# Cross network on one core: layer 2 in an order of its own, gathers regrouped, the dense network one piece per chunk

## The edit

Layer 2 gets operations of its own: F4 and F5 plain, P4 to P6 with lows on GpSimd, D4 to D6 with lows on VectorE. It has as many tiles of each kind as before. A plain operation of three tiles now stands first in both VectorE's and TensorE's order. Six of a chunk's ten gathers are issued between GpSimd's last low of layer 1 and its first of layer 2 (four before), none between P4 and P5, one before P6 and one behind it. The dense network's seven pieces are spread over seven chunks, one in each, on TensorE ahead of layer 0's last operation. ScalarE's order follows.

```diff
@@ -51,12 +51,14 @@
 
 P1, D1, P2, F1 = Op("pool", 0, 0, 3), Op("dve", 0, 3, 2), Op("pool", 0, 5, 3), Op("plain", 0, 8, 2)
 D2, P3, D3, F2 = Op("dve", 1, 0, 2), Op("pool", 1, 2, 3), Op("dve", 1, 5, 2), Op("plain", 1, 7, 3)
+F4, P4, D4, D5 = Op("plain", 0, 0, 3), Op("pool", 0, 3, 3), Op("dve", 0, 6, 2), Op("dve", 0, 8, 2)
+P5, P6, D6, F5 = Op("pool", 1, 0, 3), Op("pool", 1, 3, 3), Op("dve", 1, 6, 2), Op("plain", 1, 8, 2)
 D0 = Op("dve", 0, 0, 2)
 FA, FB, FC = Op("plain", 0, 2, 2), Op("plain", 0, 4, 2), Op("plain", 0, 6, 1)
 L0_UV = {D0: (1, 1), FA: (0, 0), FB: (0, 2), FC: (1, 3)}
 
-PRODUCTS = ((D0, FA, FB, FC), (P1, D1, P2, F1, D2, P3, D3, F2), (P1, D1, P2, F1, D2, P3, D3, F2))
-MATMULS = ((FA, FB, FC, D0), (D1, P1, F1, P2, D2, F2, D3, P3), (D1, P1, F1, P2, D2, F2, D3, P3))
+PRODUCTS = ((D0, FA, FB, FC), (P1, D1, P2, F1, D2, P3, D3, F2), (F4, P4, D4, P5, D5, P6, D6, F5))
+MATMULS = ((FA, FB, FC, D0), (D1, P1, F1, P2, D2, F2, D3, P3), (F4, D4, P4, D5, P5, F5, D6, P6))
 SPLITS = [sum(op.tiles for op in ops if op.kind != "plain") for ops in PRODUCTS]
 PLAINS = [sum(op.tiles for op in ops if op.kind == "plain") for ops in PRODUCTS]
 SPLIT_AT = (0, SPLITS[0], SPLITS[0] + SPLITS[1])
@@ -208,8 +210,12 @@
         w0b = flat(zs[0:ROWS0, 1])[:, 0:(SPLITS[0] + PLAINS[0]) * S]
         MLP = [(wt1, "wt1"), (wt1d[:], "wt1d"), (wt2, "wt2"), (wt3[:], "wt3"), (bt1[:], "bt1"), (bt2[:], "bt2"),
                (dense, "dense")]
-        MLP_STEP = {BATCH_CHUNKS * (m + 1) + 1: m for m in range(BATCHES - 1)}
         PIECES = T1 + T2 + 1
+        MLP_AT = {BATCH_CHUNKS * (m + 1) + 1 + piece: (m, piece) for m in range(BATCHES - 1) for piece in range(PIECES)}
+
+        def pieces_before(c):
+
+            return sum(step < c for step in MLP_AT)
 
         @block.sync
         def _(sp):
@@ -308,12 +314,12 @@
                 low(1, c, P2)
                 gather(c + 3, range(1, 2))
                 low(1, c, P3)
-                gather(c + 3, range(2, 6))
-                low(2, c, P1)
-                gather(c + 3, range(6, 8))
-                low(2, c, P2)
-                gather(c + 3, range(8, 10))
-                low(2, c, P3)
+                gather(c + 3, range(2, 8))
+                low(2, c, P4)
+                low(2, c, P5)
+                gather(c + 3, range(8, 9))
+                low(2, c, P6)
+                gather(c + 3, range(9, 10))
 
         @block.vector
         def _(dve):
@@ -371,18 +377,31 @@
                 product(0, c, FC)
                 low(0, c, D0)
 
-            def layer12(layer, c):
-                product(layer, c, P1)
-                product(layer, c, D1)
-                product(layer, c, P2)
-                low(layer, c, D1)
-                product(layer, c, F1)
-                product(layer, c, D2)
-                product(layer, c, P3)
-                low(layer, c, D2)
-                product(layer, c, D3)
-                product(layer, c, F2)
-                low(layer, c, D3)
+            def layer1(c):
+                product(1, c, P1)
+                product(1, c, D1)
+                product(1, c, P2)
+                low(1, c, D1)
+                product(1, c, F1)
+                product(1, c, D2)
+                product(1, c, P3)
+                low(1, c, D2)
+                product(1, c, D3)
+                product(1, c, F2)
+                low(1, c, D3)
+
+            def layer2(c):
+                product(2, c, F4)
+                product(2, c, P4)
+                product(2, c, D4)
+                product(2, c, P5)
+                low(2, c, D4)
+                product(2, c, D5)
+                product(2, c, P6)
+                low(2, c, D5)
+                product(2, c, D6)
+                product(2, c, F5)
+                low(2, c, D6)
 
             def sums(c):
                 m, k = c // BATCH_CHUNKS % 2, c % BATCH_CHUNKS
@@ -396,14 +415,14 @@
             dve.wait_ge(w_low, 3)
             layer0(0)
             for c in range(CHUNKS):
-                layer12(1, c)
+                layer1(c)
                 if c + 1 < CHUNKS:
                     layer0(c + 1)
                 if c >= 1:
                     if c // BATCH_CHUNKS >= 2 and c % BATCH_CHUNKS == 1:
                         dve.wait_ge(mlp_done, PIECES * (c // BATCH_CHUNKS - 2) + T1)
                     sums(c - 1)
-                layer12(2, c)
+                layer2(c)
             sums(CHUNKS - 1)
 
         @block.tensor
@@ -450,11 +469,11 @@
                 if m == 0 and piece == 0:
                     pe.wait_ge(mlp_loaded, 16 * len(MLP))
                 if piece == 0:
-                    pe.wait_ge(xt_copied, min(BATCH_CHUNKS * (m + 1) + 4, CHUNKS))
                     pe.wait_ge(r01_summed, BATCH_CHUNKS * (m + 1))
                     pe.wait_ge(r2_summed, BATCH_CHUNKS * (m + 1))
-                else:
+                if m + piece > 0:
                     pe.wait_ge(mlp_copied, PIECES * m + piece)
+
                 if piece < T1:
                     cols = slice(piece * P, (piece + 1) * P)
                     nc.tensor.matmul(out, wt1d[:, cols], dense[:, m * NB:(m + 1) * NB], start=True, stop=False)
@@ -482,23 +501,21 @@
             pe.wait_ge(wp_loaded[1], 16)
             pe.wait_ge(wp_loaded[2], 16)
             for c in range(CHUNKS):
-                m = MLP_STEP.get(c)
                 matmuls(1, c, D1)
                 if c + 2 < CHUNKS:
-                    if c - 1 in MLP_STEP:
-                        pe.wait_ge(mlp_copied, PIECES * (MLP_STEP[c - 1] + 1))
+                    if pieces_before(c) > 0:
+                        pe.wait_ge(mlp_copied, pieces_before(c))
                     transpose(c + 2)
-                for i, op in enumerate((P1, F1, P2, D2, F2, D3)):
+                for op in (P1, F1, P2, D2, F2, D3, P3):
                     matmuls(1, c, op)
-                    if m is not None:
-                        mlp(m, i)
-                matmuls(1, c, P3)
                 if c + 1 < CHUNKS:
                     matmuls(0, c + 1, FA)
-                    if m is not None:
-                        mlp(m, PIECES - 1)
                     matmuls(0, c + 1, FB)
                     matmuls(0, c + 1, FC)
+                if c in MLP_AT:
+                    pe.wait_ge(xt_copied, min(c + 3, CHUNKS))
+                    mlp(*MLP_AT[c])
+                if c + 1 < CHUNKS:
                     matmuls(0, c + 1, D0)
                 for op in MATMULS[2]:
                     matmuls(2, c, op)
@@ -616,41 +632,30 @@
                     out2(c - 1)
                 if c + 2 < CHUNKS:
                     copy_xt(c + 2)
-                if m is not None:
-                    mlp(m, 0)
                 high(1, c, D2)
-                if m is not None:
-                    mlp(m, 1)
                 high(1, c, P3)
-                if m is not None:
-                    mlp(m, 2)
                 high(1, c, D3)
-                if m is not None:
-                    mlp(m, 3)
-                    mlp(m, 4)
                 if c + 1 < CHUNKS:
                     high(0, c + 1, D0)
-                if m is not None:
-                    mlp(m, 5)
                 src = accumulated(1, c)
                 maps_straight(2, c, src, H)
                 maps_turned(2, c, src, H, range(Q))
-                high(2, c, P1)
                 relu(r01[low_rows, c % 2, :], src, low_rows, 1).then_inc(acc_copied, 1)
-                if m is not None:
-                    mlp(m, 6)
-                high(2, c, D1)
-                high(2, c, P2)
+                high(2, c, P4)
+                high(2, c, D4)
+                if c in MLP_AT:
+                    mlp(*MLP_AT[c])
+                high(2, c, P5)
                 if c + 1 < CHUNKS:
                     src = accumulated(0, c + 1)
                     maps_straight(1, c + 1, src, 0)
-                high(2, c, D2)
-                high(2, c, P3)
+                high(2, c, D5)
+                high(2, c, P6)
                 if c + 1 < CHUNKS:
-                    maps_turned(1, c + 1, src, 0, range(0, 2))
-                high(2, c, D3)
+                    maps_turned(1, c + 1, src, 0, range(0, 1))
+                high(2, c, D6)
                 if c + 1 < CHUNKS:
-                    maps_turned(1, c + 1, src, 0, range(2, Q))
+                    maps_turned(1, c + 1, src, 0, range(1, Q))
                     direct0(c + 1).then_inc(acc_copied, 1)
             out2(CHUNKS - 1)
             for piece in range(PIECES):
```

## The program it belongs to

```python
e = jnp.stack([tbl_f[ids[:, f]] for f in range(39)], axis=1)         # 1024 x 39 x 16
h = e
for i in range(3):                                                   # S = 128
    Fk = h.shape[1]                                                  # 39, then 64, 64
    out = relu(einsum('bfd,bgd,fgs->bsd', e, h, W[i].reshape(39, Fk, S)) + b[i][None, :, None])
    if i != 2:
        h, direct = out[:, :64], out[:, 64:]
    else:
        direct = out
    outs.append(direct)
z = sum(concatenate(outs, axis=1), axis=-1)                          # 1024 x 256
h = concatenate([z, dense_ctx], axis=1)
y = relu(relu(h @ W_top1 + b_top1) @ W_top2 + b_top2) @ W_top3
```

## Baseline

| what | before |
|---|---|
| time, median of 3 | 1408.32 us (1405.28 to 1408.42) |
| profiled execution, its own time | 1408.09 us |
| its span in the trace | 1406.3 us |
| busy TensorE / VectorE / ScalarE / GpSimd | 1240.1 / 1205.3 / 835.0 / 1032.5 us |
| mean of one product of three tiles (L353) | 1745 ns |
| mean of one product of two tiles into `zd` (L358) | 1224 ns |
| mean of one cast `zh`, three tiles / two tiles (L534) | 1476 / 1011 ns |
| mean of one low, VectorE (L363) / GpSimd (L291) | 1219 / 3496 ns |
| one gather (L283): mean on GpSimd / from issue to landing | 1125 ns / 3.4 us |
| TensorE waits for VectorE's low | 101.6 us in 33 waits |
| GpSimd waits for casts, 200 to 1200 us | 162.0 us in 51 waits |

### One profiled run, no edit

How to read it: one execution, slowest core, us unless ns; L and a number is a source line. 1 busy time by engine, 2 the same in 40 slices (tenths; PEclk the granted TensorE clock), 3 DMA queues, 4 the chain that set the end, 5 groups by cost and what they waited for, 6 DMA issues and landing times.

```text
span 1406.3 us, 13036 instructions
## 1 busy us (share of the span) xinstructions
PE 1240.1 (88%) x4272; PEld 819.7 (58%) x4272; DVE 1205.3 (86%) x933; ACT 835.0 (59%) x960; POOL 1032.5 (73%) x519
## 2 busy tenths in 40 slices
PE   0488999898999989999999989999899998999977
PEld 0245656665566656566566656666565665665654
DVE  1579999989996999999997799999999699999971
ACT  1356565666664666666656665656666556666651
POOL 7567778877785877787787687788777588774541
PEclk9899999999999999999999999999999999999988
DMA  6864554454445454445544345545554344544100
GB/s 153 169 148 95 114 122 98 107 123 110 95 95 109 85 123 109 95 95 114 122 97 108 79 89 123 122 97 107 123 115 95 80 96 108 123 109 99 32 1 1
DMA packets 78939, 143.64 MB, mean 102 GB/s; under 512 B 45326, under 2 KB 50694, under 8 KB 74775
## 3 DMA queue, kind: packets, MB, share of 16 engines
q1 hardware_dynamic: 68487, 140.16, 44.4%
q0 software_dynamic: 10240, 2.64, 2.9%
q10 hardware_dynamic: 144, 0.01, 0.0%
HBM read 138.50 MB, written 4.26 MB: 102 GB/s over the span
## 4 chain that ended last, share of the span: by engine, by line
PE 70%; ACT 11%; POOL 7%; issue 5%; DMA 3%; DVE 2%; SPq 0%; ACTq 0%; DVEq 0%; POOLq 0%
PE acc L432 18%; PE acc L443 17%; PE acc L444 16%; PE acc L445 16%; ACT hb L537 6%; POOL zl L291 4%; ACT zh L534 3%; POOL xg L283 3%; DVE zl L363 2%; DMA ly<-x_rows 1%; PE misc L466 1%; ACT r L537 1%; DMA xg<-in_table,index 1%; PE misc L461 1%; PE misc L460 1%
## 5 line engine op out<-in xcount | busy, mean ns | idle before, releaser
L291 POOL TENSOR_TENSOR zl<-zs,zh 128x1536 fp32r<-128x1536 f32 x192 | 671.0, 3496 | 264.4 <-ACT zh L534 261.3
L443 PE MATMUL acc<-zh,ws 128*128 128x512 f32 (+1 forms) x1024 | 479.8, 469 | 110.4 <-DVE zl L363 101.6
L432 PE MATMUL acc<-zp,wp 128*128 128x512 f32 (+1 forms) x960 | 441.8, 596 | 4.1 <-DVE zp L348 4.1
L444 PE MATMUL acc<-zl,ws 128*128 128x512 f32 (+1 forms) x1024 | 419.0, 409 | 0.0
L445 PE MATMUL acc<-zh,ws 128*128 128x512 f32 (+1 forms) x1024 | 417.6, 408 | 0.0
L283 POOL DMA_INDIRECT xg<-in_table,index x320 | 359.9, 1125 | 75.5 <-issue 67.9
L534 ACT CAST zh<-zs 128x1536 fp32r<-128x1536 f32 x192 | 283.4, 1476 | 173.4 <-PE acc L445 133.0
L353 DVE TENSOR_TENSOR zs<-xa,hb 128x1536 f32<-128x1536 f32 x192 | 335.1, 1745 | 23.3 <-issue 12.7
L363 DVE TENSOR_TENSOR zl<-zd,zh 128x1024 fp32r<-128x1024 f32 (+1 forms) x224 | 273.2, 1219 | 91.0 <-ACT zh L534 90.2
L534 ACT CAST zh<-zd 128x1024 fp32r<-128x1024 f32 (+1 forms) x224 | 226.4, 1011 | 170.0 <-DVE zd L358 168.4
L443 PEld LDWEIGHTS acc<-zh,ws 128*128 128x128 f32 (+1 forms) x1024 | 201.2, 197 | 216.1 <-issue 139.3
(11 more groups left out here) (32 smaller groups left out, 166.4 us busy)
## 6 DMA issues: line engine op xcount, KB each, us to landing
xa<-x_rows SPq DMA_DIRECT2D x128, 640.0 KB, 9.7
ly<-x_rows SPq DMA_DIRECT2D x96, 320.0 KB
lx<-x_rows SPq DMA_DIRECT2D x96, 160.0 KB
xg<-in_table,index POOLq DMA_INDIRECT x320, 3.4
x_rows<-xt SPq DMA_DIRECT2D x64, 40.0 KB, 4.1
wt<-in_wt SPq DMA_DIRECT2D x2, 512.0 KB, 15.6
zp<-in_w SPq DMA_DIRECT2D x1, 960.0 KB, 7.5
wt<-in_w SPq DMA_DIRECT2D x1, 960.0 KB, 9.9
```

Source lines behind the costliest of these rows:

```text
L291: nc.gpsimd.tensor_tensor(zl[:, slot, 0:op.tiles], zs[:, n % POOL_RING, 0:op.tiles], zh[:, slot, 0:op.tiles].bitcast(F32), ALU.subtract).t ...
L432: last = nc.tensor.matmul(out, wp[layer][:, at + j, :], zp[0:rows, n % PLAIN_RING, j, :], start=(first and j == 0), stop=(final and j == o ...
L443: nc.tensor.matmul(out, low, zhj, start=(first and j == 0), stop=False)
L444: nc.tensor.matmul(out, high, zlj, start=False, stop=False)
```

## A guess before measuring

The prediction took VectorE to set the pace where the change acts. From 1408 us it took 66 for layer 2's order and 20 for the dense network, then added 8 for new waits: 1330 us, range 1308 to 1366.

## Timing with the edit

The changed kernel takes 1452.54 us (median of 4, 1441.1 to 1455.03) where the kernel before took 1407.96: a ratio of 1.03, interval 1.0276 to 1.0324. It is slower by 45 us. The profiled execution spans 1452.1 us.

What follows compares the result with a forecast made beforehand.

Steps and rivals of the forecast that it cites:

- only keeps GpSimd off the path: GpSimd, layer 2: six gathers fit its idle time and P4 and P5 run back to back; no saving counted.
- the way to slower: Last gather behind P6's low lands late, TensorE waits before transposes: 3.2 us a chunk, 1421 us; slower had chance 0.04.
- the order of layer 2: F4 and P4 ahead of D4, P5 behind, hide ScalarE's casts: 2.12 us a chunk, about 66 us in 31 chunks.
- VectorE's pace: Where the change acts, VectorE sets the pace: busy 38.83 of 42.30 us, idle only before two layer 2 lows.
- The two gaps of about 1 us: VectorE's idle before two lows of layer 2, 0.98 and 1.14 us, behind ScalarE's casts; both should close.
- Spreading the dense network: One piece a chunk falls into TensorE's wait ahead of layer 2; 30 us become 10, saving 20 us.
- 1408 - 66 - 20 + 8: The forecast sum; its 8 us allow for new waits, with little slack left on TensorE beside VectorE.

## Afterwards

### Why the prediction was wrong

**The main cause.** The changed kernel is slower because it issues a chunk's last gather behind GpSimd's third low of layer 2, and so about 2.6 us behind the start of the bulk load of `xa` (four transfers of 640 KB). There it lands 8.9 to 10.3 us after its issue, and TensorE, which takes its work in order, stands 2.4 to 4.2 us ahead of that chunk's transposes in every chunk. This was shown from both sides. With the two last gathers ahead of layer 2 the changed kernel took 1344.0 us; with the gathers left where they are and only the load held back until they had landed, 1342.3 us. And the move of the gathers alone, put into the kernel before, made it 1512.3 instead of about 1408 us. The late landing costs much the same wherever it was put in or taken out:

| pair of kernels | with the late landing | without it | difference |
|---|---|---|---|
| the change; gathers early | 1452.5 | 1344.0 | 108.5 us |
| the change; load of `xa` behind the gathers | 1452.5 | 1342.3 | 110.2 us |
| the change with gathers in their old places; the load behind them | 1493.5 | 1386.0 | 107.5 us |
| the kernel before; gathers moved | 1512.3 | 1408.0 | 104.3 us |

That is 3.4 to 3.6 us in each of 31 chunks.

**The step that failed.** The prediction held that moving the gathers "only keeps GpSimd off the path", 0 us. It looked for room on GpSimd, found it, and was right in that; it didn't ask when the last gather lands and who waits for it. In its place the runs showed a cost of 104 to 110 us. The prediction knew the way to slower, a last gather behind the third low that lands late, and gave all outcomes that are slower a chance of 0.04.

What made it look harmless was the median landing of all gathers, 3.4 us. A median over 320 gathers hides the ones that matter. In one chunk of the kernel before, three gathers away from the load landed in 2.3 to 2.4 us, but the one issued at 751.4 us, 0.3 us ahead of the load of `xa`, took 6.8 us (timelines of GpSimd, SyncE and TensorE, and the view of that one gather):

```profile
751.38 0.94 POOL L283 DMA_INDIRECT xg<-in_table,index  x1 [0.30 <-issue]
...
751.65 1.87 SPq L240 DMA_DIRECT2D xa<-x_rows  x4
...
761.38 0.38 PE L417 MATMUL misc<-ident,xg 128*80 128x128 f32 x2
```

```profile
DMA to landing us min/median/max: 6.8/6.8/6.8
```

It landed at 758.2 us, 3.2 us ahead of the transposes at 761.4. That small margin was in the trace, and the change moved the gather from just ahead of the load to behind its start.

**The price of that way was near by luck.** The prediction put it at 3.2 us a chunk: a stand of 1.5 us and 1.7 us at the lower clock. Measured were 3.4 to 3.6 us, but made up otherwise. The stand was 2.9 us on average. The granted clock in the 4 us behind it was 0.50 to 0.68 in 15 of 28 chunks and 1.00 in the other 13, and TensorE's busy time over the span was 1248.4 us against 1221.2 with the gathers early, 27 us, 0.9 us a chunk. (The two add up to a little more than was lost.) The sum for that way, 1421 us, still came out 31 us too low, mostly because it counted on 66 us from the order of layer 2.

**Why a wait of 3 us does not vanish.** The loop closes on itself. In the chunk from one landing to the next, 713.5 to 756.3 us, transposes and the rest of layer 1 on TensorE took 14.5 us, the maps of layer 2, the first product and cast and GpSimd's three lows 18.0 us, and then the gather for the next transposes took 10.3 us to land: 42.8 us, with no engine busy for more than 37.4 us of them. Idle time that VectorE or TensorE has elsewhere does not shorten such a loop.

**VectorE's pace: right, where the landing doesn't hold.** The two gaps of about 1 us ahead of lows of layer 2 did close for the most part: with the gathers early VectorE waited 15.2 us for casts from 200 to 1200 us, 0.6 us once a chunk, where it was 73.4 us before. With the gathers early VectorE was busy 37.82 of 38.80 us in a chunk, and the kernel took 1344 us, 14 us above the 1330 forecast and inside the range. That VectorE alone sets the pace there is read from its busy share and not tested; in a chunk with a piece of the dense network TensorE was as busy (37.68 of 39.00 us, VectorE 37.55). The terms of the sum came out so:

- The order of layer 2 was to give 2.12 us in each of 31 chunks, 66 us. With the gathers early a chunk without a piece of the dense network went from 40.1 to 38.8 us: 1.25 us, some 39 us in all. Of the rest 0.6 us is the gap that stayed; the last 0.3 us is open.
- Spreading the dense network was to give 20 us: 10 us three times, less 0.5 us for each of 21 pieces. In the new order a piece cost 0.4 us (chunks of 39.2 to 39.3 us against 38.8), so some 24 us were left of the 32 that the three long chunks had to give: this term was about right. In the old order, with the dense network spread alone, it was worth 37 us, as a chunk with a piece was 0.3 us shorter there than one without.

Taken as measured, the dense network first and the order on top of it, the two gave 37 and 27 us (1408.0 to 1371.2 to 1344.0); either way they gave 64. In sum: 1408 - 64 + 108.5 = 1452.5 us, where 1408 - 66 - 20 + 8 was forecast. The first sum is made of differences between measured times, so it closes by itself and is no check.

**Grouping the gathers is a gain in itself**, if they stand early. With the load held back in both, gathers in their old places between the lows gave 1386.0 us and the grouped ones 1342.3. From 200 to 1200 us TensorE waited 39.1 us and VectorE 43.2 us for GpSimd's lows with the old places, and not at all with the grouped ones, where the lows P4 and P5 follow each other. Without the grouping the new order of layer 2 would not have paid: 1386.0 us against 1371.2 with the dense network spread alone. So the change carried two gains, 64 us together, and one misplaced gather that cost more than both.

**Why the landing is late.** In the changed kernel, with the load ahead of it, the last gather took 8.9 to 10.3 us; with the load held back behind it, and nothing else changed, at most 2.6 us. The Trainium skill states under "DMA: Bandwidth & Descriptors", in the section "Issuing engines are not separate DMA queues", that DMAs of the scalar, sync and gpsimd engines run on the same 16 DMA engines in the end and interleave there. By that, a gather of 8 KB issued by GpSimd is not shielded from a load that SyncE issued; the numbers here agree, and they show how uneven the sharing is: the gather lands about when most of the load has landed (its four transfers took 5.3 to 13.5 us). Where on their common way the two meet was not tested; the runs show only that the load is the cause.

### What to carry to other kernels

When a small transfer is moved to fill an engine's idle time, follow it to its landing and to who waits there, and read landing times by place, not by the median: here the one instance beside a bulk load was the one that counted. If a bulk load that can wait and a small transfer that cannot start together, let the load wait for the small one; one wait on SyncE was worth 110 us here, and the load's start 5.2 us later than with the gathers early cost nothing. Undoing half of a change is not the kernel before: the old places of the gathers in the new order took 1493.5 us and were slower than either, since there the last gather is again issued behind the load's start (by 1.6 us) and lands late.

### What was not expected of the hardware

An indirect gather of 128 rows of 64 bytes landed 2.2 to 3.2 us after its issue in quiet stretches, 6.8 us when it was issued 0.3 us ahead of a load of 2.56 MB, and 8.9 to 11.4 us when it was issued 0.4 to 3.3 us behind its start. So even a gather issued just ahead of the load can be held up by it; one issued 0.8 us ahead, in the kernel before, landed in 3.4 us.

TensorE's granted clock after a wait is not the same from chunk to chunk. Windows of the changed kernel, behind a wait of 3.31 us and behind one of 4.19 us:

```profile
713.70:718.00 4.30, 4.30 (x17) 2.90 (x16) 2.54 (x3) 2.75 (x3) 1.90 (x3) 1.00 0.26 39
...
756.40:760.40 4.00, 4.00 (x12) 3.24 (x13) 1.87 (x2) 1.29 (x3) 0.90 (x1) 0.59 0.29 43
```

Behind the first TensorE went on at the full 2.4 GHz, behind the second mostly at 1.2 GHz; in the kernel before it was at 0.60 behind a wait of 2.83 us. The longer wait does not go with the lower clock throughout: behind a wait of 2.40 us it was 0.65, behind one of 3.29 us 1.00. Over the span the mean was 0.967 after the change, 0.989 with the gathers early.
